# A later wait for GpSimd's decay spreads in the state-space stage

**Trace summary.** One profiled execution on the slowest core, in us unless ns is written; L12 is line 12 of the kernel. 1 busy time (PEld: TensorE's weight loads), 2 busy tenths in 40 slices (PEclk: granted clock), 3 DMA queues, 4 the chain that ended last, 5 costly groups with the idle time before them and its releaser, 6 DMA issues. The chain is left out here.

```text
span 255.4 us, 3695 instructions; the slowest of 8 cores (252.2 to 255.4 us)
## 1 busy us (share of the span) xinstructions
PE 209.1 (82%) x1246; PEld 136.2 (53%) x1246; DVE 188.8 (74%) x430; ACT 126.4 (49%) x237; POOL 94.6 (37%) x137
## 2 busy tenths in 40 slices
PE   6589998697457686686899998877698999998981
PEld 6468675342112342342265654753588899974641
DVE  1265688999999999999957898748866828356552
ACT  7114799995498225532126744449383124223340
POOL 5142026755425326445577111205358500102011
PEclk9759999989756589999599999999589999999999
DMA  4969930000000000000000000000010100000000
GB/s 97 247 161 276 239 90 3 0 1 0 3 0 0 0 0 1 0 0 0 3 0 0 0 5 0 0 3 0 0 25 23 26 15 3 3 0 0 3 20 22
DMA packets 10205, 8.09 MB, mean 32 GB/s; under 512 B 3558, under 2 KB 9674, under 8 KB 10186
## 3 DMA queue, kind: packets, MB, share of 16 engines
q1 hardware_dynamic: 10186, 7.86, 11.8%
HBM read 7.05 MB, written 0.26 MB: 29 GB/s over the span
## 5 line engine op out<-in xcount | busy, mean ns | idle before, releaser
L888 POOL TENSOR_TENSOR shared_region<-shared_region,m_c_sb 128x512 f32<-128x512 f32 x32 | 40.5, 1267 | 22.3 <-DVE shared_region L1348 21.8
L1014 PE MATMUL m_yps<-shared_region,ident 128*128 128x512 f32 x64 | 40.8, 724 | 6.9 <-DVE m_y L1357 3.6
L1189 ACT ACTIVATE shared_region<-m_delta,m_a_neg 128x256 f32<-128x256 f32 x64 | 27.8, 498 | 5.8 <-DVE shared_region L1348 5.7
L1014 PEld LDWEIGHTS m_yps<-shared_region,ident 128*128 128x128 f32 x64 | 12.8, 225 | 13.0 <-POOL shared_region L888 6.4
L656 DVE SCALAR_TENSOR_TENSOR f_acc<-f_s,f_gate,f_acc 128x256 f32<-128x256 f32 x30 | 14.7, 492 | 3.3 <-ACT f_s L532 2.1
L995 PE MATMUL m_Bps<-m_bc,m_sel 96*128 96x512 bf16 x22 | 9.2, 427 | 8.9 <-DVE shared_region L1348 8.9
L1348 DVE TENSOR_TENSOR_SCAN shared_region<-shared_region,m_carry,m_Bps 128x256 f32<-128x256 f32 x22 | 15.2, 729 | 0.3
L885 POOL COPY m_carry<-shared_region 128x2 f32<-128x2 f32 x16 | 3.0, 185 | 33.4 <-DVE shared_region L1348 33.4
L479 PE MATMUL m_front<-f_parts,f_zh 128*128 128x512 f16 x48 | 15.2, 400 | 0.0
L1337 DVE TENSOR_TENSOR m_Bps<-m_u,m_Bps 128x512 f32<-128x512 f32 x22 | 14.9, 675 | 0.0
L1348 DVE TENSOR_TENSOR_SCAN shared_region<-shared_region,m_Bps 128x256 f32<-128x256 f32 x22 | 13.9, 671 | 1.1 <-ACT shared_region L1189 0.6
(11 more groups left out here) (403 smaller groups left out, 541.1 us busy)
## 6 DMA issues: line engine op xcount, KB each, us to landing
split_whole<-in_L_ffn_expert_w SPq DMA_DIRECT2D x8, 256.0 KB, 8.6
s_w_in<-in_L_attn_b_W_in SPq DMA_DIRECT2D x2, 656.0 KB, 7.3
m_w_conv<-in_L_attn_a_conv_w SPq DMA_DIRECT2D x1, 1024.0 KB, 9.9
x_res<-in_L_attn_a_x SPq DMA_DIRECT2D x2, 256.0 KB, 7.5
m_w_in<-in_L_attn_a_in_proj_w SPq DMA_DIRECT2D x1, 512.0 KB, 6.4
s_w_out<-in_L_attn_b_W_out SPq DMA_DIRECT2D x1, 512.0 KB, 7.8
shared_region<-s_y SPq DMA_DIRECT2D x32, 16.0 KB, 1.8
m_w_out<-in_L_attn_a_out_proj_w SPq DMA_DIRECT2D x1, 256.0 KB, 9.0
```

Source lines behind the costliest of these rows:

```text
L888: nc.gpsimd.tensor_tensor(hc[:, step % NHC], hs[:, step % NHS], bc_mid(c_sb[:, (step // 2) % 2, n % 2, :], KD), ALU.mult).then_inc(s_hc, 1)
L1014: nc.tensor.matmul(yps[:].rearrange("p k t -> p (k t)"), ident[:], hc[:, step % NHC].rearrange("p k t -> p (k t)"), start=(n == 0), stop=( ...
L1189: ins = nc.scalar.activation(dA[:, step % NDA, m, :], delta[:, h, m, :], ACT.Exp, scale=a_neg[:, m, n:n + 1])
```

**Timings so far.**

- time, median of 3: 256.7 us (256.63 to 256.76)
- profiled execution, its own time: 257.11 us
- its span, slowest core (core 7): 255.4 us
- cores' spans: 252.2 to 255.4 us
- busy: TensorE 82%, VectorE 74%, ScalarE 49%, GpSimd 37%
- granted TensorE clock, share of full: 1.00 in 174.0 to 177.4 us, 0.81 in 177.4 to 181.2, 0.50 in 181.2 to 186.4, 0.95 in 186.4 to 188.4, 1.00 in 188.4 to 226
- VectorE, L2328 (`pp`, 128x256 operands in SBUF): 176.89 us, takes 0.42 us
- VectorE, first L2418 (mask): 198.48 us, takes 1.27 us; GpSimd's second spread runs from 195.49 for 3.72 us
- VectorE, L2353 (`gw`, waits for TensorE's shifted `qq`): 183.11 us, idle 0.59 us ahead of it

**Computes.**

```python
dt = jnp.clip(jax.nn.softplus(dt_raw + dt_bias), 0.0001, 0.5)
cum = -jnp.cumsum(jnp.mean(dt, axis=-1, keepdims=True) * theta_raw, axis=1)   # rotation angles
lam = jax.nn.sigmoid(lambda_raw)
x_gamma = xh * lam[..., None]
x_beta = x_shift * ((1.0 - lam) * jnp.exp(A * dt))[..., None]
y = _ssd_chunked(x_gamma, A, B_mat, C_mat, dt) + _ssd_chunked(x_beta, A, B_shift, C_mat, dt)
# inside _ssd_chunked, chunks of 32 tokens:
dA = (dt * A).reshape(b, c, CHUNK, H)
Lm = jnp.exp(_segsum(jnp.moveaxis(dA, 3, 2)))
Y_diag = jnp.einsum('bclhn,bcshn,bchls,bcshp->bclhp', Ch, Bh, Lm, xd)
```

**Change tried.** GpSimd's `decay_operand` waits for the semaphore `s_qq`, which VectorE raises two instructions behind `s_dA`, and so behind `pp` and `qq`. The data that it reads and its own operation stay as they were. It is called for both tiles; the second call comes long after both semaphores are up.

```diff
             def decay_operand(m):
-                pool.wait_ge(s_dA, 1)
+                pool.wait_ge(s_qq, 1)
                 nc.gpsimd.tensor_tensor(mst[:, m], bc_last(dA[:, TB + m, :], Q), bc_mid(mask_rs[:], H),
                                         ALU.mult).then_inc(s_mst, 1)
```

**Forecast.** VectorE was taken to bound the state-space stage's front. Prefix state 0.7 us sooner plus first mask 0.4 us less blocked made 1.1 us, hence 255.6 us, range 254.2 to 257.2.

**Effect.** New time over old: 1.0086, so slower.

The changed kernel takes 258.64 us (median of 6, 258.06 to 258.88) beside 256.56 us for the kernel before on the same chip: a ratio of 1.0086, 95% interval 1.0066 to 1.0106. It is slower by 2.1 us. The profiled execution took 258.54 us, with a span of 256.8 us on its slowest core (core 6).

What follows compares the result with a forecast made beforehand.

Steps and rivals of the forecast that it cites:

- The held instruction: State-space front: step-size difference freed, TensorE's operand 3.4 us sooner; second angle operation held until 181.6 us, costing VectorE 0.2 us.
- The prefix state 0.7 us sooner: TensorE's prefix state, after GpSimd's prefix product (weights 0.4 us sooner), starts near 190.9 us instead of 191.68: 0.7 us gained.
- The first mask less blocked, 0.4 us: VectorE's first mask (1.27 us, others 0.68): GpSimd's second spread ends about 1 us sooner, blocking it less, another 0.4 us.
- the two terms: Prefix state 0.7 us sooner and first mask blocked 0.4 us less, together 1.1 us.
- The clock: TensorE's granted clock, 0.5 from 181.2 to 186.4 us after its old idle; no loss from it counted in the sum.
- the strongest way to a slower kernel: TensorE idles about 2.3 us before prefix state; half clock there slows four critical matmul groups, some 2.5 us: 257.8 us.

**Why the prediction was wrong.**

The prediction was 255.6 us, faster with a chance of 0.68, in a range of 254.2 to 257.2 us. The kernel took 258.64 us beside 256.56, and was slower.

**Main cause.** TensorE comes early to the state-space stage's prefix state, waits there for GpSimd's product, and in its waits or just behind them its granted clock falls to half (1.2 GHz of 2.4); the four critical groups of matmuls that begin there (the prefix state and the three behind it) then take 8.3 us on the slowest core, where they took 4.4 in the kernel before. Shown twice: with the change in place and TensorE kept busy with 2.2 us of idle matmuls in each of its two waits, the time from the step-size difference to the end was 77.5 to 77.6 us on all eight cores, against 79.5 to 80.6 us with the change alone and 78.0 to 78.1 us before. And with only the first wait filled, the cores of one execution, with the same work and the same wait of 1.62 us, parted by the clock: 77.4 to 77.6 us on the four where it held, 79.6 or 79.7 on the three where it fell in that wait, and 78.5 on one where it fell a little later.

**The held instruction (right).** The forecast said that the step-size difference would be free of GpSimd's spread, that TensorE would get it 3.4 us sooner, and that the second angle operation, from SBUF to SBUF, would be held instead. The difference went from 3.81 to 0.42 us, and that angle operation from 0.23 to 3.63 us. The Trainium skill has the rule on the page "SBUF — State Buffer", section "Who interferes with whom": a VectorE instruction in a 2-port mode, or one with two SBUF inputs beside a GpSimd instruction that reads SBUF, and the GpSimd instruction shut each other out for a whole instruction, by order of issue; tensor_scalar is among the operations that can take such a mode. The trace agrees with a hold on both, the tensor_tensor of two SBUF inputs (3.81 us beside the spread) and the tensor_scalar from SBUF to SBUF (3.63 us). The angle operation ahead of it, which reads PSUM, took 0.28 us in both kernels; but it began 0.16 us ahead of the spread and lay beside it for 0.12 us only, so it says little.

**The prefix state 0.7 us sooner (right way, a little small).** The forecast had GpSimd's prefix product, which the prefix state waits for, 0.4 us sooner, because the held angle operation would cost VectorE 0.2 us. It cost 0.03 us: counted from the start of the step-size difference, that operation ended at 4.30 us instead of 4.27. The product began 0.66 us sooner, and the prefix state at 13.4 us instead of 14.3 on the slowest cores, 1.0 us sooner.

**The first mask less blocked, 0.4 us (wrong way).** This is VectorE's first product of the decays with the mask, which stood behind GpSimd's second spread. The forecast had that spread end 1 us sooner; with both waits filled it ended 1.5 us sooner. But the mask then took longer, 1.63 us beside 1.27 before. It came to its turn at the moment when the spread ended, and GpSimd's next product got in first: 1.08 us held, then about 0.55 us of its own. Before, the mask had been waiting already, and that product took longer, 1.53 us. Which of the two gets in is worth 0.6 us: in the kernel before with its old wait filled by 3.6 us of idle matmuls, one core had the mask in first, 0.69 us long, and ended 76.9 us after the step-size difference, the others with the clock held at 77.5 to 77.7. So the two terms came to 0.5 us with the clock held, not 1.1 us.

**The clock (the step that failed).** The forecast took the case in which the clock stays up as the likeliest, and so put the fall at nothing in its sum. It gave the other case, with 2.5 us and 257.8 us, only as the strongest way to a slower kernel, inside a chance of 0.17 for slower. The clock fell on all eight cores. The forecast saw one wait of 2.3 us ahead of the prefix state (measured 2.36 on the two cores that still had their clock there), but not the wait of 1.96 us for the head decays before it, just behind which the other six cores lost their clock. The size of the fall was fair: against the same kernel with both waits filled it costs 2.0 us on six cores and 2.9 and 3.0 us on the two others, beside the 2.5 us forecast. The 257.8 us came out low because the gain it was set against was 0.5 us and not 1.1; besides, 255.6 plus 2.5 is 258.1. On the slowest core the four groups take 8.3 us instead of the 4.7 with the waits filled, 3.6 us more; a part comes back further on, where the mask, so late, is not blocked at all (0.69 us instead of 1.63), and that core's end was 2.9 us later than with the waits filled. The mask on that core (timeline):

```profile
200.22 0.69 DVE L2418 TENSOR_TENSOR s_e<-s_e,s_cbm 128x512 f32<-128x512 f32 x1
```

The profile of the kernel before showed the clock at half behind TensorE's old wait of 3.76 us; what it does behind shorter ones could not be read from it, and a median of 255.6 us with such a chance beside it was too sure.

**Why the old fall had cost little.** Before, the clock was at half too, from 181.2 to 186.4 us. But in those 5.2 us VectorE was busy for 4.3 with the weights of GpSimd's prefix product and other operands, and that product then ended at 191.29 us, only 0.4 us before the prefix state began: little of TensorE's delay was left there. With that old wait filled by 3.6 us of idle matmuls, and nothing else changed, seven of eight cores ended 77.7 us or less after the step-size difference, instead of 78.1. The old fall cost about 0.5 us. The change moved the fall to where VectorE waits for its matmuls: on the slowest core VectorE stood idle 2.97 us for the prefix state and 4.32 us for the state sums, and in the kernel before 0 and 1.60 us. On the eighth core of that run the clock fell about the start of the prefix state, after a wait of 1.33 us, and it ended at 80.0 us. In that kernel GpSimd's spread stands in its old place, so the loss is not bound to the moved spread; it came where TensorE arrived early. The Trainium skill's page "TensorE: Matmul & The Clock Gate", section "What's actually happening", says that the gate follows how busy TensorE has been recently. The traces agree: idle matmuls alone, with no use of their results, 2.2 us of them in each wait, held the clock at 1.00 up to and through the prefix state.

**What to carry to other kernels.**

An engine that is let go earlier (here by 3.4 us), but whose next operand comes hardly earlier (here by 0.7 us), mostly moves its wait; look up where the new wait lies and which matmuls run behind it at half clock. Moving the start of a GpSimd instruction of 3.7 us here only changed which VectorE instruction stood beside it (3.81 us of one became 3.63 us of another), and the gain is what is left after that one. To test whether a loss is the clock's, fill TensorE's wait with idle matmuls, sized from the trace to just under the wait: with fills of 3.3 and 4.2 us for waits of 2.0 and 2.4 the same test gave 257.43 us, and with 2.2 us in each 256.44 us, the kernel before being at 256.6 us beside both.

**What the runs showed of the hardware that was not expected.**

- Waits of the same length do not always end the same way. With the first wait filled, a wait of 1.62 us ahead of the prefix state left the clock at 1.00 on four cores and was followed by 0.50 on three others of the same execution; with the old gap filled, a wait of 1.33 us was followed by half clock on one core, and one of 1.34 us was not on another. The times of that last kernel lie in two groups, 255.5 to 256.6 and 257.8 to 259.0 us; that the clock parts them is not shown.
- The clock can be lost behind shorter waits. None in the changed kernel was as long as the 3.76 us of before, and all eight cores lost it: six just behind the wait of 1.96 us, two in the wait of 2.36 us that followed.
- A VectorE and a GpSimd instruction that come to their turn just as another GpSimd instruction ends do not always go in the same order. In the kernel before with its old wait filled to size, with starts alike to 0.03 us, the mask took 1.63 us and GpSimd's product 1.07 on six cores, and 0.69 and 1.62 us on a seventh, which ended about 0.6 us sooner.
- One matmul of the identity, 128x128 in f32, took 0.23 us at full clock and 0.33 us on average in a fill that began at half clock (5.99 us for 18).
